# A fused Perceiver layer on eight cores: new order of the loads and of the last query groups in the first two tiles

### What does this kernel compute?

```python
# x (8,64,256), ctx_768 (8,1601,192); everything float32
x = x + attention(layernorm(x), ctx_768, Wq, Wk, Wv, Wo, bo)   # 16 heads of 64, softmax over 1601 keys
x = x + ssm(layernorm(x), ...)                                 # rms norm, projections, scan over 64 tokens
x = x + ffn(layernorm(x), weight, bias)                        # fp6-rounded input and weight, 256 x 256

def attention(x, context, Wq, Wk, Wv, Wo, bo):
    q, k, v = x @ Wq, context @ Wk, context @ Wv
    attn = softmax(einsum('bhqd,bhkd->bhqk', q, k) / 8)
    return einsum('bhqk,bkhd->bqhd', attn, v) @ Wo + bo
```

### What does the change do?

Seven edits, all in the prologue and in tiles 0 to 2:

- SyncE: the order of loads becomes group 0, column chunks 0 and 1, group 1, column chunks 2 and 3, rows, groups 2 and 3.
- TensorE: three matmuls of 256 columns on a cleared piece of `prob` (their result is not used) stand where the projection of group 1 stood; that projection follows the scores of chunk 0 of tile 0.
- TensorE, ScalarE, VectorE: the projection of groups 2 and 3 and its placing move from the end of tile 0 to step 6 (tile 1, chunk 2); their q' from steps 4 and 5 to steps 7 and 8.
- ScalarE: the high parts of the rows move from tile 0 and the start of tile 1 into steps 4, 5 and 6.
- ScalarE and VectorE: q' of group 0 is finished right after column chunk 0; column chunks 2 and 3 are prepared after group 1 is placed.
- VectorE: the low part of q' of group 1 is taken ahead of the maximum of chunk 3 rather than after it.
- q' of groups 1 to 3 all use bank 7, each waiting for the one before to be read; the wait of the first product with the rows for all four groups of q' is gone.

```diff
-LATE_QK = {4 + k: EARLY_Q + 1 + k for k in range(QGROUPS - EARLY_Q - 1)}
+LATE_Q, LATE_QK = 6, {7 + k: EARLY_Q + 1 + k for k in range(QGROUPS - EARLY_Q - 1)}
...
-    Q_BANK, QP_BANK = [bank[4], bank[5], bank[4]], [bank[6 + j % 2] for j in range(QGROUPS)]
+    Q_BANK, QP_BANK = [bank[4], bank[5], bank[7]], [bank[7 if j else 6] for j in range(QGROUPS)]
...  # SyncE
-            for c in range(NG):
+            for c in range(NG // 2):
                 load_columns(c)
-            for j in range(EARLY_Q, QGROUPS):
-                load_q(j)
+            load_q(EARLY_Q)
+            for c in range(NG // 2, NG):
+                load_columns(c)
             for g in range(NG):
                 load_rows(g)
+            for j in range(EARLY_Q + 1, QGROUPS):
+                load_q(j)
...  # GpSimd
+            pool.memset(prob[:, 0:DM], 0.0)
...  # ScalarE
             place_q(0)
-            for c in range(NG):
-                columns_tail(c)
-            for j in range(EARLY_Q):
-                qprime_high(j)
+            columns_tail(0)
+            qprime_high(0)
+            columns_tail(1)
             place_q(1)
+            columns_tail(2)
+            columns_tail(3)
...
-                    if t == 0 and 1 <= c <= 2:
-                        rows_high(c - 1)
-                    if t == 0 and c == NG - 1:
+                    if t == 1 and c == 0:
+                        rows_high(0)
+                        rows_high(1)
+                    if t == 1 and 1 <= c <= 2:
+                        rows_high(c + 1)
+                    if step == LATE_Q:
                         place_q(2)
-                    if t == 1 and c <= 1:
-                        rows_high(c + 2)
...  # VectorE
             place_q(0)
-            for c in range(NG // 2):
-                columns(c)
-            for j in range(EARLY_Q):
-                qprime_low(j)
+            columns(0)
+            qprime_low(0)
+            columns(1)
             place_q(1)
-            for c in range(NG // 2, NG):
-                columns(c)
+            columns(2)
+            columns(3)
...
-                    if t == 0 and c == NG - 1:
+                    if t == 0 and c == 2:
                         qprime_low(EARLY_Q)
+                    if step == LATE_Q:
                         place_q(2)
...  # TensorE
+            def keep_warm(count, moving):
+
+                for _ in range(count):
+                    pe.matmul(misc[:, 0:DM], ident[:], moving, start=True, stop=True)
...
-                if t == 0 and g == 0:
-                    pe.wait_ge(s_qpL, QGROUPS * len(RUNS))
...
-            project_q(1)
+            keep_warm(3, prob[:, 0:DM])
...
+                    if step == LATE_Q:
+                        project_q(2)
                     if t >= 1:
                         transpose_group(t - 1, c)
+                    if step in LATE_QK:
+                        project_qk(LATE_QK[step])
...
+                    if t == 0 and c == 0:
+                        project_q(1)
                     if t == 0 and c == 1:
                         project_qk(EARLY_Q)
-                    if t == 0 and c == NG - 1:
-                        project_q(2)
-                    if step in LATE_QK:
-                        project_qk(LATE_QK[step])
```

More of the change, by code:

```diff
@@ L1243, in project_q @@
                 b, (j0, j1) = Q_BANK[batch], Q_BATCHES[batch]
+                if batch == 2:
+                    pe.wait_ge(s_qpL, (EARLY_Q + 1) * len(RUNS))
                 for j in range(j0, j1):
@@ L1256, in project_qk @@
                 need = min(j1 for _, j1 in Q_BATCHES if j < j1)
-                wait(pe, s_qpL, (j - 1) * len(RUNS))
+                wait(pe, s_qpL, j * len(RUNS) if j > 1 else 0)
                 pe.wait_ge(s_qdA, need)
@@ L1376, in project_out @@
                 last.then_inc(s_op, 1)
-            def keep_warm(count):
-                for _ in range(count):
-                    pe.matmul(misc[:, 0:DM], ident[:], wdT[:, 0, :], start=True, stop=True)
             def tail(p, name, i):
@@ L1498, in tail @@
                         pe.matmul(out_ps[0:NQ, 0:DM], yT[:, h, :], opT[:, h, :], start=False, stop=False)
-                    keep_warm(2)
+                    keep_warm(2, wdT[:, 0, :])
                 if name == "ffn_quant":
@@ L1524, in _ @@
                         project_v(t - 2)
-                    if t == 1 and c == 0:
-                        pe.wait_ge(s_qdA, QGROUPS)
-                        pe.wait_ge(s_qdD, QGROUPS)
+                    if step == LATE_Q:
+                        project_q(2)
                     if t >= 1:
                         transpose_group(t - 1, c)
+                    if step in LATE_QK:
+                        project_qk(LATE_QK[step])
                     if t >= 2 and c == 0:
@@ L1559, in _ @@
                         pe.wait_ge(s_xbc, 1)
+                        pe.wait_ge(s_qpL, QGROUPS * len(RUNS))
                         wait(pe, s_misc, misc_turn("xb", 0))
@@ L1613, in _ @@
             tail(LAST, "mean", 0)
-            keep_warm(3)
+            keep_warm(3, wdT[:, 0, :])
             tail(LAST, "ffn_transpose", 0)
```

### Where does the old version spend its time?

The page is one execution under the profiler, slowest core; times in us unless marked ns, Lnnn a source line. Parts: engine busy times, 40 slices in busy tenths (PEclk is TensorE's granted clock), DMA queues, the critical chain, the costliest instruction groups (busy, mean ns, idle before and its releaser), DMA issues.

```text
span 158.0 us, 3535 instructions; the slowest of 8 cores (155.8 to 158.0 us)
## 1 busy us (share of the span) xinstructions
PE 142.6 (90%) x979; PEld 127.0 (80%) x979; DVE 95.4 (60%) x226; ACT 76.5 (48%) x217; POOL 62.7 (40%) x88
## 2 busy tenths in 40 slices
PE   5883999989999999999999999889999978898882
PEld 5772898979899899999999998779896858767560
DVE  0347535658745843955844834937966667968571
ACT  3133036966854764453354465658501478960110
POOL 5029007483040030000020449998465799970000
PEclk9999999999999999999999999999999999999999
DMA  2999999910000000000000027000000027000000
GB/s 71 211 275 306 323 321 253 187 42 0 0 4 0 0 6 0 4 0 4 0 4 0 0 18 250 4 2 0 2 4 0 0 16 253 5 0 0 4 4 17
DMA packets 6289, 10.23 MB, mean 65 GB/s; under 512 B 925, under 2 KB 3902, under 8 KB 6142
## 3 DMA queue, kind: packets, MB, share of 16 engines
q1 hardware_dynamic: 6270, 10.00, 23.6%
HBM read 9.92 MB, written 0.08 MB: 63 GB/s over the span
## 4 chain that ended last, share of the span: by engine, by line
PE 61%; issue 8%; POOL 7%; ACT 6%; DVE 5%; DMA 5%; SPq 4%; POOLq 1%; DVEq 0%; ACTq 0%
PE bank L1323 12%; PE bank L1304 7%; PE bank L1325 5%; DMA decay<-wq 5%; PE bank L1283 4%; PE bank L1374 4%; PE bank L1286 3%; PE bank L1289 3%; PE bank L1292 3%; PE bank L1293 3%; PE bank L1480 3%; ACT decay L755 3%; POOL decay L417 3%; POOL rows L423 2%; PE bank L1357 2%
## 5 line engine op out<-in xcount | busy, mean ns | idle before, releaser
L1323 PE MATMUL bank<-rows,ptH 128*128 128x386 f32 (+1 forms) x104 | 34.0, 378 | 0.7 <-DVE qpL L949 0.7
L963 DVE TENSOR_REDUCE cmax<-bank 128x1 f32<-128x384 f32 (+2 forms) x32 | 18.1, 567 | 14.5 <-PE bank L1293 14.3
L726 ACT ACTIVATE ptH<-bank 128x384 fp32r<-128x384 f32 (+1 forms) x32 | 16.3, 518 | 21.3 <-PE bank L1304 21.1
L1325 PE MATMUL bank<-rows,ptL 128*128 128x194 f32 (+1 forms) x104 | 26.2, 252 | 0.0
L974 DVE TENSOR_TENSOR ptL<-bank,ptH 128x384 fp32r<-128x384 f32 (+1 forms) x32 | 18.7, 587 | 11.7 <-ACT ptH L726 11.5
L1080 DVE TENSOR_TENSOR_SCAN state<-decay,bank 128x512 f32<-128x512 f32 x16 | 18.8, 1212 | 4.5 <-PE bank L1458 1.9
L1323 PEld LDWEIGHTS bank<-rows,ptH 128*128 128x128 f32 (+1 forms) x104 | 19.6, 189 | 1.1 <-issue 0.9
L1325 PEld LDWEIGHTS bank<-rows,ptL 128*128 128x128 f32 (+1 forms) x104 | 19.9, 191 | 0.0
L718 ACT ACTIVATE prob<-bank,nmax 128x384 f32<-128x384 f32 (+2 forms) x32 | 17.3, 592 | 0.7 <-DVE nmax L967 0.6
L1480 PE MATMUL bank<-decay,ident 128*128 128x256 f32 x62 | 16.3, 392 | 1.0 <-DVE decay L1085 0.4
L1304 PE MATMUL bank<-ident,prob 128*128 128x128 f32 (+1 forms) x104 | 16.6, 275 | 0.0
(11 more groups left out here) (250 smaller groups left out, 282.7 us busy)
## 6 DMA issues: line engine op xcount, KB each, us to landing
decay<-wq SPq DMA_DIRECT2D x4, 256.0 KB, 7.9
decay<-wk SPq DMA_DIRECT2D x4, 256.0 KB, 7.9
wo_s<-wo SPq DMA_DIRECT2D x1, 1024.0 KB, 9.6
bcr<-bc_scratch SPq DMA_DIRECT2D x2, 512.0 KB, 4.9
ct<-bc_scratch SPq DMA_DIRECT2D x2, 512.0 KB, 5.3
state<-ctxT SPq DMA_DIRECT2D x4, 192.0 KB, 6.1
bcr<-ctx SPq DMA_DIRECT2D x2, 288.0 KB, 8.8
state<-ctxT SPq DMA_DIRECT2D x2, 256.0 KB, 5.4
```

What stands on the lines that cost most here:

```text
L726: act.activation(ptH[i % PT_BUFS][:, 0:n, :], pt_of(t, g)[:, 0:n * P].rearrange("p (n q) -> p n q", n=n), ACT.Copy).then_inc(s_ptH, 1)
L963: ins = dve.tensor_reduce(cmax[:, t % 2, c:c + 1], bank[c][:, 0:n], AX.X, ALU.max)
L1323: pe.matmul(o_of(t)[:, 0:RW], ptH[i % PT_BUFS][0:m, k, :], rows[0:m, k0 + k, :], start=k0 + k == 0, stop=False)
L1325: last = pe.matmul(o_of(t)[:, 0:RH], ptL[i % PT_BUFS][0:m, k, :], rows[0:m, k0 + k, 0:RH], start=False, stop=k0 + k == KT - 1)
```

### How fast was the old version?

| | us |
|---|---|
| median of 3 runs (lowest, highest) | 159.23 (159.01, 160.33) |
| the profiled execution's own time | 159.63 |
| span of its slowest core (5) | 158.0 |
| spans of the other cores | 155.8 to 157.2 |
| PE busy on core 5 | 142.6 (90%) |
| DVE, ACT, POOL busy | 95.4 (60%), 76.5 (48%), 62.7 (40%) |

### What was predicted before the run?

TensorE was taken as the bound. Start 1.4 and rows wait 0.7, less projection 1.8 and q' stall 0.5, gave -0.2; about 0.7 for the slowest core made about 0.5 us gained: 158.7 us, range 157.2 to 160.4.

### What happened to the run time?

Run time went up by 1.3%.

| | before | after |
|---|---|---|
| median, us (lowest, highest) | 159.24 (159.01, 160.33) | 161.61 (160.82, 164.24) |
| ratio after to before, 95% interval | | 1.013 (1.0086 to 1.0174) |
| span of core 0 in the profiled execution | 156.2 | 158.6 |

What follows compares the result with a forecast made beforehand.

Steps and rivals of the forecast that it cites:

- The early clock: Three unused matmuls before tile 0's scores: full clock near 17.4 us on the slowest core, 4.7 us earlier, worth 2.3 us.
- The start of tile 0 and tile 1: Scores of tile 0 begin near 15.2 us; the first exponential ends near 24.2 us, 1.4 us earlier.
- The projection at step 6: Projection of groups 2 and 3, moved into tile 1, fills no wait there and costs 1.8 us.
- The clock in the new idle time: Ahead of the first exponential: clock may fall in a new idle of 2 us; no term in the sum.
- the strongest way to the slower side: Clock rises only near 19 us or falls before the exponential: 160.9 us; slower by over 1% had chance 0.14.
- The stall of late q': q' of group 2, due for tile 2, adds a stall of about 0.5 us.
- The wait ahead of the first product with the rows: TensorE's wait for the last q' before that product goes, a gain of 0.7 us.
- About 0.7 us for the slowest core: Gain added because the slowest core's late clock would no longer set the maximum over cores.

### Why was the prediction wrong?

The forecast was 158.7 us, 0.5 us faster; the kernel took 161.61 us, 1.3% slower. The main cause: the change opens an idle time of 2.9 us on TensorE ahead of tile 1, moves 1.75 us of projection out of it onto the path, and lets the clock fall behind it. Filling that idle time with unused matmuls and changing nothing else kept the granted clock at 1.00, cut the stretch from the first scores of tile 1 to those of tile 2 from 12.68 to 11.12 us (1.4 us of it are left at step 9) and the ratio from 1.013 to 1.0063. The share of the projection is read from the trace.

- **The early clock: right, and larger than forecast.** The three fillers were to bring full clock near 17.4 us. It is full at about 12.3 to 14.0 us on the cores of the trace, and on core 6 it had never fallen, in place of 18 to 22.
- **The start of tile 0 and tile 1: right in size.** On the slowest core tile 0's scores were put at 15.2 us and the start of tile 1 1.4 us earlier. That core starts late from its first projection on; the trace of the changed kernel has no such core, but with the idle time filled three started tile 0 at 14.6 us and tile 1 at 24.6, 1.1 us earlier than the slowest core before. Core 0 starts tile 1 1.35 us earlier. The reason given also holds: columns 2 and 3 are prepared only after group 1 is placed, and TensorE waits 0.54 us for them, then 2.86 us for the exponential behind four maxima.
- **The projection at step 6: right in the changed kernel.** It costs 1.75 us there (27.95 to 29.68 us, no wait beside it). With the clock kept up by unused matmuls, putting it back at the end of tile 0 and its weights ahead of the rows gained 1.0 us from tile to tile on core 0, since the rows were then not ready, and on half of the cores nothing by step 9.
- **The clock in the new idle time: the step that failed.** The prediction knew of an idle of 2 us, named the falling clock as the strongest way to the slower side at 160.9 us, and left it out of the sum. The idle time is 2.86 us and the fall costs 1.6 us. All eight cores show it.
- **The stall of late q': mis-sized.** Forecast 0.5 us, ahead of tile 2 only. Measured 0.27 us there, 0.14 us ahead of the first low product, and 1.1 us at step 9, where the residual's transposes use bank 7 and wait for the last q' to be read from it: 1.5 us together. That wait follows from the change (bank 7 for all late q') and was not followed.
- **The wait ahead of the first product with the rows, 0.7 us: gone, as said.**
- **"About 0.7 us for the slowest core" was not there** to be added. It was put down to a clock that rises late in tile 0. But the slowest core is behind before the fillers: its first projection runs at half clock and its first q' starts at 10.6 us, where six of the others start at 9.0 to 9.7 (the seventh is late too, but had its weights earlier), and the change does not touch that.

The sum with measured terms, on core 0: -1.35 (start) + 1.75 (projection) + 1.6 (clock) + 1.5 (late q') - 0.7 (rows) - 0.3 (the part after step 9) = +2.5 us; its span went from 156.2 to 158.6 us. Behind the start of tile 1 the forecast had a loss of 1.6 us (1.8 + 0.5 - 0.7); it measured 4.0. On a late core the start gives 1.1 us, and 24.6 + 18.8 + 117.2 makes a span of 160.6 us, an estimate: the executions of 162.25 and 162.26 us have cores of 160.6 and 160.7, those near 160.9 have none above 159.3. Which executions have a late core differs from one to the next, in either kernel, so part of the distance between two medians is chance.

By the Trainium skill's page "TensorE: Matmul & The Clock Gate", Part 1, "the default state is throttled, and activity releases the throttle", and idleness restores it. The trace agrees: 2.86 us without a matmul, then 0.59 of full clock over the next 4 us. The same section has the monitor run freely, unaligned to a kernel's start, and the rise does differ from core to core, from 18 to 22 us before the change.

What stays open: the wait at step 9 was not removed by itself. Taking the q' early turned it into a wait in tile 1, worth 0.2 us on four cores and 1.5 us on the four that waited for the last loads. The later preparation of the rows was not undone alone either; the waits of 1.0 and 1.6 us behind it are seen in traces of other variants. No variant was clearly faster than the kernel before: the best two are the kernel before with the three early fillers alone, and the changed kernel with the projection, the q' of groups 2 and 3 and their loads back in place and the idle time filled, with ratios of 0.995 (0.9902 to 0.9998) and 0.9969 (0.9937 to 1.0).

### What carries over to other kernels?

Before moving work off a wait, look at what that wait becomes: work inside an idle time is free and also holds TensorE's clock, and an idle time emptied by the move is paid twice, here 1.75 us of moved work and 1.6 us of clock. Where one shared PSUM bank and one load order tie several moves together, undoing one of them alone need not help: with the projection alone put back, its weights still loaded last, the kernel took 162.44 us against 161.61. So follow each tensor from its load to its last reader before judging a move. A clock brought up early helps only as far as the slowest core has it: with three fillers alone put into the kernel before, four cores took 154.2 to 154.6 us, the slowest 158.4.

### What did the runs show of the hardware?

- A gap need not be empty of work for the clock to fall. With the projection back in it and its weights loaded ahead of the rows, core 2 idled 1.13 us before tile 1, after 0.54 and some 0.2 us earlier, and still had 0.67 over 22 to 26 us. With unused matmuls in it and 0.70 us idle, it stayed at 1.00. Two of the eight cores of the first of these kernels also idled only 0.70 us, and kept the clock.
- The granted clock in the record can read 1.00 while matmuls run at half pace: on core 5 before the change it reads 1.00 throughout, and 384 columns take 0.32 us at 20.8 us and 0.18 us at 22.5 us. Durations of like matmuls settle it.
- The same unused matmuls cost 2.2 us on one core and 1.46 on another of one execution, as the clock rose in them or before, and the shorter ones left the wait in which the clock fell again.
- VectorE's addition of a 64 x 256 tile lasted 0.41 us when it began with no GpSimd operation under way (between two of them, core 0 of the kernel with the projection and its loads back in place and the idle time filled), and 1.82 us beside GpSimd's multiplication of 1.89 us in the changed kernel, which is part of the late q' at step 9. Core 0 of the changed kernel, both engines:

```profile
35.40 1.89 POOL L588 TENSOR_TENSOR wo_s<-wo_s,wo_mean 128x1024 f32<-128x1024 f32 x1
35.74 1.82 DVE L1187 TENSOR_TENSOR xb<-xb,bo_r 64x256 f32<-64x256 f32 x1
```

  The Trainium skill's page "SBUF — State Buffer", section "SBUF: two separate sides", calls the port pair of the two engines "an exclusive lock, not a bandwidth split". The rows agree: VectorE's operation ends when GpSimd's does, within 0.3 us (37.56 and 37.29).
